# Scale, shift and Gelu on pixel rows in the three middle image passes of a Fourier-layer network

### What does this kernel compute?

```python
for i in range(LAYERS):                                   # LAYERS = 4
    w1 = w1r[i] + 1j * w1i[i]
    w2 = w2r[i] + 1j * w2i[i]
    x1 = spectral_conv(h, w1, w2)                         # rfft2, 2 x 12x12 modes mixed, irfft2
    x2 = jnp.einsum('bchw,oc->bohw', h, conv_w[i]) + conv_b[i][None, :, None, None]
    h = x1 + x2
    h = jnp.transpose(h, (0, 2, 3, 1))
    h = layer_norm(h, ln_g[i], ln_b[i])                   # over the 32 channels, then gain and shift
    if i < LAYERS - 1:
        h = gelu(h)
    h = jnp.transpose(h, (0, 3, 1, 2))
```

### Which lines change?

Layers 0 to 2 run a new function, `middle_pass`, in place of `forward_pass`. In it gain and shift are held as rows of 32 channels on every partition, and VectorE applies them to `normed` in place, in two instructions more for a unit (`scale`, `shift_up`). ScalarE takes Gelu of `normed` straight into `hb`, with pixels on the partitions. TensorE then turns `hb` to channels (`ta`), and ScalarE copies that to `hout` (`hout_copy`). The other turn of a unit and VectorE's copy to `hb` are left out. `normed` has four buffers instead of two, the inverse transform has a PSUM bank of its own (`zbank`), and in VectorE's order the copies of the forward transform (`f_copies`) now come ahead of the sums. The turn to channels is 6 slots behind the accumulation, and the store of `hout` comes in slot 6 rather than 3. `accumulate`, `forward`, `evacuate`, the loads and the stores of the spectrum are those of `forward_pass`.

```diff
--- before.py
+++ after.py
@@ -589,6 +589,390 @@
+def middle_pass(nc, layer, T):
+
+    ZU = 7
...
+        gain = m.sb("gain", [128, C])
+        shift = m.sb("shift", [128, C])
...
+        normed = m.sb("normed", [128, 4, 512])
...
+        zbank = m.ps("zbank", [128, 512])
+        ta = m.ps("ta", [128, 512])
...
+        row = lambda v: v.rearrange("(o c) -> o c", o=1).broadcast_to([128, C])
+        loads += [(gain[:, :], row(T["ln_g"][layer])), (shift[:, :], row(T["ln_b"][layer]))]
...
+            def _(dve):
+                dve.wait_ge(consts_in, ALL_IN)
+                dve.tensor_scalar(gain[:, :], gain[:, :], float(C) ** 0.5, None, ALU.mult).then_inc(prepared, 1)
...
+                def sums(q, g):
+                    if q.exists:
+                        n = unit(q, g)
+                        wait(dve, squared, n + 1)
+                        wait(dve, rooted, n - 3)
+                        dve.tensor_reduce(ssq[:, g % 4, :], square[:, g % 2, :].rearrange("p (n c) -> p n c", c=C), AX.X,
+                                          ALU.add).then_inc(summed, 1)
+
+                def normalise(q, g):
+                    if q.exists:
+                        n = unit(q, g)
+                        wait(dve, rooted, n + 1)
+                        wait(dve, hb_made, n - 3)
+                        dve.tensor_tensor(normed[:, g % 4, :].rearrange("p (n c) -> p n c", c=C),
+                                          accs[g % 4][:, :].rearrange("p (n c) -> p n c", c=C),
+                                          rstd[:, g % 4, :].unsqueeze(2).broadcast_to([128, 16, C]), ALU.mult).then_inc(norm_made, 1)
+
+                def scale(q, g):
+                    if q.exists:
+                        wait(dve, norm_made, unit(q, g) + 1)
+                        v = normed[:, g % 4, :].rearrange("p (n c) -> p n c", c=C)
+                        dve.tensor_tensor(v, v, gain[:, :].unsqueeze(1).broadcast_to([128, 16, C]), ALU.mult).then_inc(scaled, 1)
+
+                def shift_up(q, g):
+                    if q.exists:
+                        wait(dve, scaled, unit(q, g) + 1)
+                        v = normed[:, g % 4, :].rearrange("p (n c) -> p n c", c=C)
+                        dve.tensor_tensor(v, v, shift[:, :].unsqueeze(1).broadcast_to([128, 16, C]), ALU.add).then_inc(shifted, 1)
+
+                def f_copies(q, s):
+                    evacuate(dve, dve.tensor_copy, f_dve, 1, q, s)
+
+                def body(q):
+                    for s in range(GROUPS):
+                        shift_up(*q.back(s, 4))
+                        scale(*q.back(s, 3))
+                        normalise(*q.back(s, 2))
+                        f_copies(q, s)
+                        sums(q, s)
+
+                quad_times(dve, body, first=0)
+
...
+            def _(act):
+                copy = lambda dst, src: act.activation(dst, src, ACT.Copy)
...
+                def gelu(q, g):
+                    if q.exists:
+                        n, gg, par = unit(q, g), g // 2, g % 2
+                        wait(act, shifted, n + 1)
+                        wait(act, f_made, (q.n - 1) * FM + (1 if g < 4 else 4))
+                        wait(act, ta_made, n - GROUPS + 1)
+                        dst = hb[:, gg // 2, par:4:2, 2 * (gg % 2):2 * (gg % 2) + 2, :].rearrange("p c t n -> p t c n")
+                        act.activation(dst, normed[:, g % 4, :].rearrange("p (t c n) -> p t c n", t=2, c=2), ACT.Gelu).then_inc(hb_made, 1)
+
+                def hout_copy(q, g):
+                    if q.exists:
+                        wait(act, ta_made, unit(q, g) + 1)
+                        if g == 0:
+                            stored(act, h_stored, q, 2)
+                        at = 8 * (g // 2)
+                        dst = hout[:, q.parity, at * 128:(at + 8) * 128].rearrange("p (t r n) -> p t r n", r=2, n=128)[:, :, g % 2, :]
+                        copy(dst, ta[:, :].rearrange("p (t n) -> p t n", t=4)).then_inc(hout_copied, 1)
+
+                def z_copy(q, k):
+                    if not q.exists or k >= ZU:
+                        return
+                    wait(act, z_made, q.n * ZU + k + 1)
+                    if k < 3:
+                        wait(act, z_made, q.n * ZU)
+                        copy(z1[:, :, :, 16 * k:16 * k + 16].rearrange("p b a (k r) -> p k (b a) r", k=4),
+                             zbank[:, :].rearrange("p (k h r) -> p k h r", k=4, r=4)).then_inc(z_copied, 1)
+                    else:
...
+                def body(q):
+                    for s in range(GROUPS):
+                        gelu(*q.back(s, 5))
+                        squares(q, s)
+                        z_copy(q + 1, s)
+                        evacuate(act, copy, f_act, 0, q, s)
+                        if s == 1:
+                            store_x(q + -2)
+                        hout_copy(*q.back(s, 6))
+                        if s == 6:
+                            store_h(q + -1)
...
+            def _(pe):
...
+                def prepare(q, k):
+                    if not q.exists or k >= ZU:
+                        return
+                    wait(pe, z_copied, q.n * ZU + k)
...
+                def accumulate(q, g):
+                    if not q.exists:
+                        return
+                    wait(pe, norm_made, unit(q, g) - 3)
+                    if g == 0:
+                        loaded(pe, in_loaded, q)
+                        wait(pe, z_copied, q.n * ZU + ZU)
+                    if g % 2 == 0:
+                        wait(pe, norm_made, unit(q, g) - 2)
+                        for par in range(2):
+                            rows = slice(64 * par, 64 * par + 49)
...
+                def to_channels(q, g):
+                    if q.exists:
+                        gg, par = g // 2, g % 2
+                        wait(pe, hb_made, unit(q, g) + 1)
+                        wait(pe, hout_copied, unit(q, g))
+                        for t in range(4):
+                            place, c = divmod(8 * (gg % 2) + 2 * t + par, 4)
+                            mm = pe.transpose(ta[:, 128 * t:128 * t + 128], hb[:, gg // 2, c, place, :], ident[:, :])
+                        mm.then_inc(ta_made, 1)
+
+                def forward(q, s):
+
+                    q = q + (-2 if s < 2 else -1)
+                    if not q.exists or s == 4:
...
+                    if s in (2, 5):
+                        half = s // 3
+                        free(2 * half, 2 * half)
+                        pe.wait_ge(hb_made, q.n * GROUPS + 4 * half + 4)
+                        for c in range(4):
+                            for r in range(2):
+                                mm = pe.matmul(fp[r][32 * c:32 * c + 32, :], f1[64 * r:64 * r + 64, :],
+                                               hb[64 * r:64 * r + 64, half, c, :, :].rearrange("p t n -> p (t n)"), start=True, stop=True)
+                        mm.then_inc(f_made, 1)
...
+                def body(q):
+                    for s in range(GROUPS):
+                        accumulate(q, s)
+                        prepare(q + 1, s)
+                        to_channels(*q.back(s, 6))
+                        forward(q, s)
+
+                quad_times(pe, body)
+
...
@@ -2053,7 +2437,7 @@
     for layer in range(LAYERS):
         mix_pass(nc, layer, T)
         if layer < LAYERS - 1:
-            forward_pass(nc, layer, T)
+            middle_pass(nc, layer, T)
         else:
             final_pass(nc, layer, T)
     attention_pass(nc, T)
```

More of the change, by code:

```diff
@@ L587, in body, with evacuate, take, _ @@
                         to_channels(*q.back(s, 3), at.n * ZU + min(s + 1, ZU) if at.exists else 0)
+                quad_times(pe, body)
+def middle_pass(nc, layer, T):
+    ZU = 7
+    with ExitStack() as ctx:
+        m = Store(nc, ctx, f"p{layer + 1}")
+        ident = m.sb("ident", [128, 128])
+        gain = m.sb("gain", [128, C])
+        shift = m.sb("shift", [128, C])
+        powers = m.sb("powers", [128, 2, 16])
+        ssq = m.sb("ssq", [128, 4, 16])
+        rstd = m.sb("rstd", [128, 4, 16])
+        square = m.sb("square", [128, 2, 512])
+        normed = m.sb("normed", [128, 4, 512])
+        hin = m.sb("hin", [128, 2, PX])
+        yq = m.sb("yq", [ROWS, 2, M2, 128])
+        z1 = m.sb("z1", [128, 16, 2, 64])
+        z2 = m.sb("z2", [128, 2, 16, 128])
+        gi = m.sb("gi", [ROWS, 128])
+        emat = m.sb("emat", [128, 128])
+        centre = m.sb("centre", [128, 128])
+        block = m.sb("block", [128, 4, C])
+        convrow = m.sb("convrow", [128, C])
+        convdiag = m.sb("convdiag", [128, 4, C])
+        wconv = m.sb("wconv", [128, 128])
+        biascol = m.sb("biascol", [128, 1])
+        hout = m.sb("hout", [128, 2, PX])
+        hb = m.sb("hb", [128, 2, 4, 4, 128])
+        spec = m.sb("spec", [128, 2, 512])
+        a1 = m.sb("a1", [128, M2, H, 2])
+        a2 = m.sb("a2", [128, M2, 128])
+        xq = m.sb("xq", [128, 2, 2, 384])
```

(232 more changed lines are left out.)

### Where does the old version spend its time?

How to read it: one execution, slowest core, us unless ns; L and a number is a source line. 1 busy time by engine, 2 the same in 40 slices (tenths; PEclk the granted TensorE clock), 3 DMA queues, 4 the chain that set the end, 5 groups by cost and what they waited for, 6 DMA issues and landing times. The chain is left out here.

```text
span 13440.0 us, 214762 instructions
## 1 busy us (share of the span) xinstructions
PE 12484.9 (93%) x66080; PEld 7849.2 (58%) x66080; DVE 9029.5 (67%) x21833; ACT 8373.5 (62%) x16933; POOL 4742.7 (35%) x4689
## 2 busy tenths in 40 slices
PE   8979996999699879999969968999999999999999
PEld 4546775777577644444448854555555555555555
DVE  6754553555355534444468847888888888888887
ACT  5634552555255435555559955777777777777776
POOL 8956773777377624444410001111111111111110
PEclk9988997999799979999989988999999999999999
DMA  2254446443644441111100031000000000000000
GB/s 88 102 125 135 144 145 133 145 145 140 132 148 146 136 88 38 45 44 38 37 7 1 0 117 42 7 14 7 14 7 14 7 14 7 14 7 14 7 7 12
DMA packets 876897, 831.47 MB, mean 62 GB/s; under 512 B 625188, under 2 KB 821860, under 8 KB 838372
## 3 DMA queue, kind: packets, MB, share of 16 engines
q1 hardware_dynamic: 479524, 472.34, 12.3%
q10 hardware_dynamic: 396288, 346.06, 8.0%
HBM read 448.89 MB, written 369.43 MB: 61 GB/s over the span
## 5 line engine op out<-in xcount | busy, mean ns | idle before, releaser
L1978 PE MATMUL ff_kvp<-ff_w,ff_table 128*128 128x512 f32 x8192 | 4221.3, 597 | 0.3 <-ACT ff_kvt L1865 0.2
L1899 ACT ACTIVATE ff_e<-ff_sump,ff_minus 128x512 f32<-128x512 f32 x4096 | 2813.4, 687 | 1265.7 <-PE ff_sump L1970 1253.2
L1815 DVE SCALAR_TENSOR_TENSOR ff_w<-ff_sump,ff_e 128x512 f32<-128x512 f32 x4096 | 2790.3, 685 | 654.9 <-ACT ff_e L1899 612.8
L1970 PE MATMUL ff_sump<-ff_zt,ff_pick 128*128 128x512 f32 x4096 | 3214.2, 785 | 2.2 <-DVE ff_w L1815 1.1
L317 POOL TENSOR_TENSOR p_rstd<-p_ssq,p_powers 128x16 f32<-128x16 f32 x1024 | 2981.7, 2912 | 80.3
L1978 PEld LDWEIGHTS ff_kvp<-ff_w,ff_table 128*128 128x128 f32 x8192 | 1436.2, 190 | 716.8 <-issue 595.4
L1970 PEld LDWEIGHTS ff_sump<-ff_zt,ff_pick 128*128 128x128 f32 x4096 | 776.5, 190 | 1064.6 <-issue 745.8
L349 DVE TENSOR_REDUCE p_ssq<-p_square 128x16 f32<-128x512 f32 x1024 | 700.7, 684 | 844.3 <-ACT p_square L388 840.0
L400 ACT ACTIVATE p_hout<-p_turnp,p_shift,p_gain 128x512 f32<-128x512 f32 x1024 | 796.8, 778 | 470.8 <-PE p_turnp L518 341.6
L1733 POOL TENSOR_TENSOR ff_nthr<-ff_minus,ff_thr 128x1 f32<-128x1 f32 x512 | 98.0, 191 | 2423.6 <-DVE ff_thr L1806 2423.6
L388 ACT ACTIVATE p_square<-p_acc 128x512 f32<-128x512 f32 x1024 | 611.5, 597 | 518.7 <-PE p_acc L508 452.6
(11 more groups left out here) (239 smaller groups left out, 21815.5 us busy)
## 6 DMA issues: line engine op xcount, KB each, us to landing
h_odd<-p_hout ACTq DMA_DIRECT2D x64, 2048.0 KB, 6.3
p_hin<-h_odd SPq DMA_DIRECT2D x64, 2048.0 KB, 9.0
h_even<-p_hout ACTq DMA_DIRECT2D x64, 2048.0 KB, 6.3
p_hin<-h_even SPq DMA_DIRECT2D x64, 2048.0 KB, 8.8
spectrum_in<-p_xq ACTq DMA_DIRECT2D x256, 144.0 KB
m_xi<-spectrum_in SPq DMA_DIRECT2D x48, 768.0 KB, 11.4
spectrum_out<-m_yo ACTq DMA_DIRECT2D x48, 768.0 KB, 10.3
p_yq<-spectrum_out SPq DMA_DIRECT2D x128, 288.0 KB, 9.6
```

The source lines that it names most:

```text
L1815: dve.scalar_tensor_tensor(out=w[:, c % 4, :], in0=sump[c % 3][:, :], scalar=0.0, in1=e[:, c % 4, :], op0=ALU.is_ge, op1=ALU.mult).then_in ...
L1899: act.activation(e[:, c % 4, :], sump[c % 3][:, :], ACT.Exp, bias=minus8[:, 0:1]).then_inc(exped, 1)
L1970: pe.matmul(sump[c % 3][:, :], pick[:, place % 2, c % 8, :], zt[:, b.parity, place, :], start=True, stop=True).then_inc(summed, 1)
L1978: pe.matmul(kvp[:, :], table[:, b.u, c, :], w[:, c % 4, :], start=(c == 0), stop=(c == KCH - 1)).then_inc(kv_made, 1)
```

### What were the times without the change?

| | before |
|---|---|
| median of 3 runs | 13444.65 us (13439.74 to 13445.83) |
| profiled execution: time, span | 13441.83 us, 13440.0 us |
| PE busy | 12484.9 us, 93% |
| DVE busy | 9029.5 us, 67% |
| ACT busy | 8373.5 us, 62% |
| POOL busy | 4742.7 us, 35% |
| mean granted clock of TensorE | 0.961 |

### What was predicted before the run?

TensorE was taken to bound the middle passes: 4.12 us a unit less 0.53 us of turns, about 3.6, plus 0.16 us of waits, 3.76; over 768 units 277 us less, 13167 us. Predicted 13165 us, range 13040 to 13300 us.

### Did it help?

New time over old: 0.9776, so faster.

The changed kernel takes 13141.26 us (median of 4 runs, 13135.29 to 13151.31) against 13445.24 us of the kernel before: ratio 0.9776, 95% interval 0.9759 to 0.9792, or 304 us less. The profiled execution is the slowest of its four, at 13151.31 us.

A forecast was written before the change was run, and what follows sets the result against it.

The forecast's parts named there:

- TensorE set the pace: Three middle passes: TensorE busy 394.97 of 400 us, the other engines at most 301.07 us; a unit takes 4.12 us.
- The price of a removed group of turns: TensorE, each unit: one group of four turns removed, 0.53 us start to start, so a unit falls to about 3.6 us.
- Not all of it is kept: TensorE waits for VectorE's late multiply: 1.3 us in 8 units, 0.16 us each, giving 3.76 us a unit.
- A second wait of about half the size: Another short slot of the quad: TensorE waits perhaps half of some 0.9 us again.
- The other engines stay below the pace: Per unit VectorE 3.06, ScalarE about 2.93, GpSimd about 3.1 us, all below 3.6 us, none with much to spare.
- The sum: Whole kernel: 768 units x 0.36 us = 277 us less, 13167 us.
- The slower outcome: VectorE's and ScalarE's waits for one another chain through the slots: 4.25 us a unit, 13540 us; slower given 0.05.

### Why was the prediction right?

It forecast 13165 us in a range of 13040 to 13300 us; 13141.26 us were measured. The main cause was named: TensorE sets the pace of these passes, and it has four turns less to make in each unit. Several sizes were off, and in one step two errors cancelled. Point by point:

**TensorE set the pace, and four turns in each unit were what mattered.** This held, and it is the main cause of the 304 us. With one group of four turns put back in each unit (the remaining turn made twice) the kernel took 13358.26 us, 217 us more. The other 87 us were not isolated by a run. A part that the forecast did not have is visible in the two traces: before, the turn shared its PSUM bank with the inverse transform, and TensorE waited for that. In 800 us of the first middle pass (us in total, times, longest), before:

```profile
PE p_turnp L518 <- ACT p_z L382: 9.4, 24, 0.4
PE p_turnp L481 <- ACT p_hout L400: 0.6, 3, 0.2
```

Those 10.0 us over 193 units are 0.05 us a unit, or 40 us in 768 units, at most. In the changed kernel, where the inverse transform has a bank of its own, TensorE has no such wait in the same stretch. No run gave the old kernel that bank alone.

**The price of a removed group of turns, 0.53 us.** Nearly right, a little low. A unit has eight of the accumulating matmuls that read `wconv`. This is their row for the same 600 us, in the kernel before and in the changed kernel with VectorE's sums put ahead of the forward transform's copies, where TensorE is busy for 593 of 600 us:

```profile
L508 PE MATMUL p_acc<-p_wconv,p_hin 128*128 128x128 f32 x1160 | 160.5, 281 | 0.0
```

```profile
L902 PE MATMUL p_acc<-p_wconv,p_hin 128*128 128x128 f32 x1344 | 190.3, 285 | 0.0
```

They make 145 and 168 units, or 4.14 and 3.57 us a unit. The difference of 0.57 us holds the removed group and the 0.05 us of waits for the shared bank, less 0.04 us for which TensorE still waits for the multiply; so the group is worth some 0.56 us. The whole times agree: 13445.24 less 13007.38 us is 438 us, 0.57 us in each of 768 units. A repeated group, back to back with its twin, cost less: with it a unit took 4.06 us (197 in 800 us) with 0.06 us of waits in it, against 3.57 us with 0.04 us, so 0.47 us. Why the two differ was not tested.

**Not all of it is kept, since the multiply comes late.** This was the step that turned about 3.6 us a unit into 3.76: VectorE does the forward transform's copy, sum, shift, scale and multiply in a row, and TensorE's accumulation has to wait for the multiply. The mechanism held; the size came out partly by luck. TensorE's waits in 800 us of the changed kernel:

```profile
PE p_acc L898 <- DVE p_normed L760: 45.2, 81, 0.9
PE p_ta L913 <- ACT p_hout L791: 0.2, 1, 0.2
```

45.2 us over 214 units are 0.21 us each; 0.16 us had been forecast. The wait itself can be read off one quad. TensorE first, then VectorE, in the changed kernel (start us, us):

```profile
1603.15 1.13 PE L898 MATMUL p_acc<-p_z,p_emat 49*128 49x512 f32 x4 [0.52 <-DVE p_normed L760]
...
1609.22 1.13 PE L898 MATMUL p_acc<-p_z,p_emat 49*128 49x512 f32 x4 [0.20 <-DVE p_normed L760]
...
1613.02 1.06 PE L902 MATMUL p_acc<-p_wconv,p_hin 128*128 128x128 f32 x8
1613.92 0.62 PE L913 MATMUL p_ta<-p_ident,p_hb 128*128 128x128 f32 x4
1614.38 1.04 PE L947 MATMUL p_fp<-p_ident,p_a 128*128 128x128 f32 x8
1616.34 1.13 PE L898 MATMUL p_acc<-p_z,p_emat 49*128 49x512 f32 x4 [0.93 <-DVE p_normed L760]
```

```profile
1613.22 0.56 DVE L672 COPY p_a<-p_fp 128x384 f32<-128x384 f32 x1 [0.98 <-PE p_fp L941]
1613.70 0.67 DVE L752 TENSOR_REDUCE p_ssq<-p_square 128x16 f32<-128x512 f32 x1
1614.29 0.68 DVE L774 TENSOR_TENSOR p_normed<-p_normed,p_shift 128x512 f32<-128x512 f32 x1
1614.89 0.71 DVE L768 TENSOR_TENSOR p_normed<-p_normed,p_gain 128x512 f32<-128x512 f32 x1
1615.52 0.68 DVE L760 TENSOR_TENSOR p_normed<-p_acc,p_rstd 128x512 f32<-128x512 f32 x1
```

The forward transform's turns (`p_fp`, from 1614.38 us) are the last work of the short slot, which began at 1613.02 us and was 2.40 us long, as forecast. VectorE was released only at 1613.22 us by the slot before, then made copy, sum, shift, scale and multiply one behind the other, and was done at 1616.20 us. TensorE's accumulation started at 1616.34 us, 0.93 us after the matmuls ahead of it. Some 0.9 us had been forecast, from a row of 3.3 us less the slot of 2.4 us. But the row took only 2.98 us (1613.22 to 1616.20 us), and what made up for that had been left out: VectorE began it 0.20 us behind the start of the slot, and TensorE went on 0.14 us behind its end. That the two cancelled was luck. A second wait of about half the size was forecast and was 0.52 us; a third of 0.20 us was not, so a quad waited 1.65 us and not 1.3 us.

With the sum put ahead of the copy, out of this row, the wait was 0.31 us and the kernel took 13007.38 us. With the multiply at the head of the row it took 13014.83 us, and with shift and scale left out altogether 13002.93 us. So this order costs 126 to 138 us, 0.16 to 0.18 us a unit, and nothing else in VectorE's added work costs time that these runs can show, with intervals of some 20 us to either side.

**The other engines stay below the pace.** This held for the time, but the sizes were off in both directions. VectorE is busy for 2.89 us a unit (617.91 us over 214 units; 3.06 forecast), since its operations start 0.60 us apart in a row though each is listed with 0.68 to 0.69 us. ScalarE has 2.48 us (530.42 us; 2.93 forecast): the copy added 0.598 us, but Gelu from SBUF took 0.637 us where Gelu with scale and bias from PSUM took 0.778 us, and neighbours overlap in the busy time. GpSimd has 3.34 us (715.83 us; 3.1 forecast), see below.

**The sum.** A unit went from 4.14 to 3.74 us in the first middle pass; 768 units times 0.40 us are 307 us, against the 304 us measured and the 277 us forecast. The forecast took 0.53 us for the removed work less 0.16 us of waits; the runs gave 0.57 less 0.17 us, since 0.04 of the 0.21 us of waits stay when the order is mended. So the 27 us between forecast and result lie in the removed turns and the shared bank. The slower outcome, a chain of waits between VectorE and ScalarE through the slots, did not come: in 800 us TensorE waited 0.2 us for ScalarE's copy.

### What carries over to other kernels?

Where one engine is busy for 99% of a stage, work moved off it to engines busy for less than 60% can pay what it took there, 0.57 us a unit here; price it by the start of the next group, not by the span that a row lists. Then look at where the moved work stands in the other engine's order. Here a sum and two added operations, which start 0.60 us apart, stood between a late release and the one result that TensorE awaited. That left 0.40 of the 0.57 us, and swapping two lines, so that the sum came ahead of the released copy, brought 134 us back. Two small changes told cost from position: making the suspected work twice, and reordering it without changing its amount.

### What did the runs show of the hardware?

GpSimd's instructions grew longer where they began while VectorE combined two operands from SBUF. Its power took 2.912 us on average before and 3.034 us in the changed kernel (the add ahead of it 0.219 and 0.345 us in the same 800 us), with the same operands. In the changed kernel, GpSimd (start us, us):

```profile
1608.61 2.91 POOL L730 TENSOR_TENSOR p_rstd<-p_ssq,p_powers 128x16 f32<-128x16 f32 x1
1611.49 0.22 POOL L728 TENSOR_TENSOR p_ssq<-p_ssq,p_powers 128x16 f32<-128x16 f32 x1
1611.79 2.91 POOL L730 TENSOR_TENSOR p_rstd<-p_ssq,p_powers 128x16 f32<-128x16 f32 x1
1614.67 0.38 POOL L728 TENSOR_TENSOR p_ssq<-p_ssq,p_powers 128x16 f32<-128x16 f32 x1
1615.13 3.24 POOL L730 TENSOR_TENSOR p_rstd<-p_ssq,p_powers 128x16 f32<-128x16 f32 x1
```

And VectorE beside the end of the first row, the second and the start of the third:

```profile
1610.93 0.69 DVE L768 TENSOR_TENSOR p_normed<-p_normed,p_gain 128x512 f32<-128x512 f32 x1
1611.56 0.69 DVE L760 TENSOR_TENSOR p_normed<-p_acc,p_rstd 128x512 f32<-128x512 f32 x1
```

The power from 1611.79 us began beside the multiply `L760`, which reads PSUM and SBUF, and took 2.91 us. The add and the power from 1614.67 and 1615.13 us began beside shift (`L774`) and scale (`L768`), which both read two SBUF operands (VectorE's rows further up, 1614.29 to 1615.60 us), and took 0.38 and 3.24 us. The power from 1608.61 us ended beside a scale and took 2.91 us all the same. In the 600 us from 1200 us on, 60 of 161 powers began beside a scale, and each took 3.23 or 3.24 us; the other 101 took 2.91 or 2.92 us.

The growth follows what VectorE's instruction had left. At 1614.67 us the shift had 0.30 us of its listed time left, and the add grew by 0.16 us. At 1615.13 us the scale had 0.47 us left, and the power grew by 0.33 us. The add from 1611.49 us had only 0.13 us of a scale left and kept its 0.22 us. With the sums put ahead of the copies there are longer cases, GpSimd first and then VectorE:

```profile
1605.63 3.46 POOL L730 TENSOR_TENSOR p_rstd<-p_ssq,p_powers 128x16 f32<-128x16 f32 x1
...
1615.80 0.66 POOL L728 TENSOR_TENSOR p_ssq<-p_ssq,p_powers 128x16 f32<-128x16 f32 x1
```

```profile
1605.63 0.68 DVE L774 TENSOR_TENSOR p_normed<-p_normed,p_shift 128x512 f32<-128x512 f32 x1
...
1615.71 0.69 DVE L768 TENSOR_TENSOR p_normed<-p_normed,p_gain 128x512 f32<-128x512 f32 x1
```

Here 0.68 and 0.60 us were left, and the power and the add grew by 0.55 and 0.44 us. In all four cases the growth is the rest of VectorE's instruction less 0.13 to 0.16 us.

With gain and shift left out both were back at 0.217 and 2.910 us. What had not been expected is that they were so too with the multiply first, though VectorE did the same operations there. GpSimd and then VectorE in that run:

```profile
1613.80 0.22 POOL L728 TENSOR_TENSOR p_ssq<-p_ssq,p_powers 128x16 f32<-128x16 f32 x1
1614.09 2.91 POOL L730 TENSOR_TENSOR p_rstd<-p_ssq,p_powers 128x16 f32<-128x16 f32 x1
```

```profile
1612.90 0.68 DVE L752 TENSOR_REDUCE p_ssq<-p_square 128x16 f32<-128x512 f32 x1
1613.86 0.69 DVE L760 TENSOR_TENSOR p_normed<-p_acc,p_rstd 128x512 f32<-128x512 f32 x1 [0.28 <-POOL p_rstd L730]
1614.47 0.68 DVE L774 TENSOR_TENSOR p_normed<-p_normed,p_shift 128x512 f32<-128x512 f32 x1
1615.07 0.69 DVE L768 TENSOR_TENSOR p_normed<-p_normed,p_gain 128x512 f32<-128x512 f32 x1
```

Here the multiply stands beside the add and the start of the power. Shift and scale begin 0.38 and 0.98 us into the power; it took 2.91 us, and they took 0.68 and 0.69 us as elsewhere. The 336 shifts and scales of the 600 us from 1200 us on all begin 0.13 us or more into a power, and take 0.68 or 0.69 us. So a GpSimd instruction that begins beside shift or scale waits for the rest of it, while shift and scale wait for no power that is under way. Against the short add VectorE lost a little: in the changed kernel 60 scales began when an add had 0.15 to 0.17 us left, and took 0.70 or 0.71 us.

By the Trainium skill, "SBUF — State Buffer", section "Who interferes with whom", a VectorE instruction with two SBUF inputs contends with a GpSimd instruction that reads SBUF, since its second input comes through the shared read interface. The traces agree on which instructions meet. By the Trainium skill, "SBUF — State Buffer", section "Summary: rules for kernel authors", the second one to issue then fully blocks until the first has finished. The traces agree where GpSimd came second, with a growth of up to 0.55 us for the power. They do not where VectorE came second to a power, as it began and ended within 2.91 us of power at its usual length. Why, no run shows.

It did not set the time: with GpSimd's power at 3.035 us on average in the run with the sums put ahead of the copies, the kernel took 13007.38 us, and with 2.910 us 13002.93 and 13014.83 us.
